# One of four one-hots of the matrix fill moves from GpSimd to two activations on ScalarE, and VectorE's sums stand two visits behind its one-hots

## The chip, the cores and the metric

One core of a Trainium2 chip runs one launch of the kernel. The metric is the device time of one execution in microseconds, as the median of several runs. A core has five engines with a queue of their own each: TensorE (PE; its weight loads are shown apart as PEld), VectorE (DVE), ScalarE (ACT), GpSimd (POOL) and SyncE (SP). They run side by side and wait for one another by semaphores. A DMA is issued by an engine's queue and then runs on the core's 16 DMA engines.

## The reference

A graph network of four layers on 3125 nodes of 32 numbers and 100000 edges, sorted by target node: an attention layer, a relational layer, a smoothing and three attention layers with batch normalisation, each with a layer norm behind it. The change touches the smoothing alone:

```python
w = edge_weight[:, None]
X = emb
for _ in range(num_layers):          # 3
    msgs = w * X[col]                # col = source node of an edge
    X = jax.ops.segment_sum(msgs, row, num_segments=n)   # row = target node
return X
```

## The kernel before

The smoothing multiplies three times by the same sparse matrix, so the kernel writes that matrix out once as a dense one in DRAM (`dense_d`, function `dense_fill`) and then uses it three times (`dense_layers`). Ahead of that, `dense_plan` works out the visits.

The edges lie in tiles of 128, one edge on each partition. The dense matrix is cut into windows of 8 target nodes. A window's rows are 128 pairs of (target in the window, low 4 bits of the source number), its 196 columns (`HIS`) the high bits of the source number. A visit is one tile of edges met with one window; there are 1176 of them (`VISITS`), taken four to a turn of the loop (`RING` = 4 slots, `u` = 0 to 3), so 294 turns. Turn `i`, slot `u` is visit `v` = 4i + u. One visit is:

- VectorE, line 2162: a one-hot of the key, times the edge's weight, 128x128, into slot `u` of `spots`.
- GpSimd, line 2184: a one-hot of the high source bits, 128x196, into slot `u` of `his`: the column of the visit's high numbers is compared with a row of counts (`hi_no`). Once a turn, line 2180 first copies the turn's four columns of numbers next to each other, and waits for that copy.
- TensorE, line 2195: the matmul of the two one-hots into PSUM, which adds up edges that meet in one cell. In f32 it is recorded as two weight loads and two matmuls. Line 2197 adds a matmul of constant bf16 data that nobody reads (the filler).
- VectorE, line 2155: the sum in slot `u` of `sums`: the PSUM result plus the previous slot's sum times `v_keep`, which is 1 where the window is the same as that of the visit before and 0 otherwise.
- SyncE (slots 0 and 2) and ScalarE (slots 1 and 3), line 2207: the store of a sum to `dense_d`. Line 2205 first loads the window's number from SBUF into a register (a value load), then the queue waits for the sum, then it issues the DMA.

Semaphores keep the order: `hot` counts VectorE's one-hots, `high` GpSimd's, `made` the matmuls, `summed` the sums, `stored0` to `stored3` landed stores. The one-hots of visit v and the matmul of v each need what visit v-4 left in their slot; a sum needs that the store of v-4 from its slot has landed. VectorE's queue holds the one-hot of v and then the sum of v-1. The loop is written out four visits long (`groups`, its branch is recorded at line 101); each engine runs its own copy of it. On SyncE and ScalarE the code above is all that their queues hold in this stage.

Of the kernel before, what the change touches and what calls it, by code (L numbers as in the profile page):

```python
# [28 lines left out]
ACT = mybir.ActivationFunctionType  # L29
# [10 lines left out]
RING = 4  # L40
# [7 lines left out]
HIS = -(-N // LOS)  # L48
# [40 lines left out]
def need(eng, sem, value):  # L89

    if not isinstance(value, int) or value > 0:
        eng.wait_ge(sem, value)

def groups(eng, body, turns=G // RING):

    for i in range(2):
        for u in range(RING):
            body(i, u)  # L100
    with eng.Fori(2, turns, 1) as i:
        for u in range(RING):
            body(i, u)
# [2028 lines left out]
def dense_fill(nc, m):  # L2132

    spots = m.one_hots[:, 0:RING * P].rearrange("p (n q) -> p n q", n=RING)
    at = RING * P
    his = m.one_hots[:, at:at + RING * HIS].rearrange("p (n h) -> p n h", n=RING)
    sums = m.big[:, 0:RING * HIS].rearrange("p (n h) -> p n h", n=RING)
    filler = m.iota_b[:, :].unsqueeze(1).to_broadcast([P, K, P])
    turns = VISITS // RING

    def before(u):
        return (u + RING - 1) % RING

    with ExitStack() as ctx:
        s = Stage(nc, "fill")
        block = ctx.enter_context(nc.Block())

        @block.vector
        def _(dve):
            def add(i, u):  # L2150
                v = i * RING + u
                dve.wait_ge(s("made"), v + 1)
                need(dve, s("summed"), v)
                need(dve, s(f"stored{u}"), 16 * i)
                nc.vector.scalar_tensor_tensor(out=sums[:, u, :], in0=sums[:, before(u), :],  # L2155
                                               scalar=m.v_keep[:, bass.ds(v, 1)], in1=m.ps[:, u, 0:HIS],
                                               op0=ALU.mult, op1=ALU.add).then_inc(s("summed"), 1)

            def body(i, u):
                v = i * RING + u  # L2160
                need(dve, s("made"), v - RING + 1)
                nc.vector.tensor_scalar(spots[:, u, :], m.iota_row[:, :], m.v_key[:, bass.ds(v, 1)],
                                        m.v_w[:, bass.ds(v, 1)], ALU.is_equal, ALU.mult).then_inc(s("hot"), 1)
                if u:
                    add(i, u - 1)
                elif not isinstance(i, int) or i:
                    add(i - 1, RING - 1)
            nc.vector.memset(sums[:, RING - 1, :], 0.0)
            groups(dve, body, turns)
            add(turns - 1, RING - 1)  # L2170

        @block.gpsimd
        def _(pool):
            numbers = m.lin[:, 0, 0:RING]

            def body(i, u):
                v = i * RING + u
                if not u:
                    need(pool, s("high"), v)
                    nc.gpsimd.tensor_copy(numbers, m.v_hi[:, bass.ds(v, RING)]).then_inc(s("numbers"), 1)  # L2180
                    pool.wait_ge(s("numbers"), i + 1)
                need(pool, s("made"), v - RING + 1)
                pool.sem_inc(s("place"), 1)
                nc.gpsimd.tensor_scalar(his[:, u, :], m.hi_no[:, :], numbers[:, u:u + 1], None, ALU.is_equal  # L2184
                                        ).then_inc(s("high"), 1)
            groups(pool, body, turns)

        @block.tensor
        def _(pe):
            def body(i, u):  # L2190
                v = i * RING + u
                pe.wait_ge(s("hot"), v + 1)
                pe.wait_ge(s("high"), v + 1)
                need(pe, s("summed"), v - RING + 1)
                nc.tensor.matmul(m.ps[:, u, 0:HIS], spots[:, u, :], his[:, u, :], start=True, stop=True  # L2195
                                 ).then_inc(s("made"), 1)
                nc.tensor.matmul(m.ps[:, RING + u, :], m.ident_b[:, :], filler, start=True, stop=True)
            groups(pe, body, turns)

        def store(eng, slots):  # L2200
            def body(i, u):
                if u not in slots:
                    return
                v = i * RING + u
                home = eng.value_load(m.v_home[0:1, bass.ds(v, 1)], min_val=0, max_val=NWIN + RING - 1)
                eng.wait_ge(s("summed"), v + 1)
                eng.dma_start(m.dense_d.rearrange("(w p) h -> w p h", p=P)[bass.ds(home, 1)].rearrange("a p h -> (a p) h"),
                              sums[:, u, :]).then_inc(s(f"stored{u}"), 16)
            groups(eng, body, turns)
            for u in slots:  # L2210
                eng.wait_ge(s(f"stored{u}"), 16 * turns)

        @block.sync
        def _(sp):
            store(sp, (0, 2))

        @block.scalar
        def _(act):
            store(act, (1, 3))

def dense_layers(nc, m):
# [384 lines left out]
```

## Time and profile before

| | before |
|---|---|
| median of 3 runs | 9029.54 us |
| lowest and highest | 9022.85 and 9043.28 us |
| the profiled execution | 9049.5 us |
| its span, first to last instruction | 9047.8 us |
| mean granted TensorE clock in the span | 0.919 |
| the fill, first copy of line 2180 to last matmul of line 2197 | 3059.4 to 4152.8 us |

### The profile page before, as it was taken

How to read it: one execution, taken by the hardware profiler on the slowest of the kernel's cores; microseconds unless marked ns; L12 is line 12 of the kernel's file. 1: busy time of each engine (PE TensorE's matmuls, PEld its weight loads, DVE VectorE, ACT ScalarE, POOL GpSimd, SP SyncE). 2: the span in 40 equal slices, each digit the busy share in tenths (PEclk: the TensorE clock that was granted, in tenths of full speed). 3: DMA queues.
4: the chain of work that ended last, by engine and by line, in shares of the span. 5: the costliest groups of instructions: out<-in, count | busy, mean ns of one | idle time of the engine just before them, and what ended most of it. 6: DMA issues, size and time to landing. Idle time of an engine off the chain costs nothing. (4 is left out here: it accounts for less than half of the span.)

```text
span 9047.8 us, 173792 instructions
## 1 busy us (share of the span) xinstructions
PE 7237.7 (80%) x30975; PEld 5443.4 (60%) x30976; DVE 6065.8 (67%) x11094; ACT 1220.5 (13%) x5089; POOL 5055.9 (56%) x5672
## 2 busy tenths in 40 slices
PE   0899969899999777775557888866788877788886
PEld 0899969878888433342234666653566655466664
DVE  1333346588886477772037899966889985789896
ACT  0222221100001000000011111111111112111111
POOL 0777740077664488883027776606767722777660
PEclk9999999899998899997668999978999996999998
DMA  9444446455553133336746777725777752677772
GB/s 42 104 119 122 119 107 186 141 146 155 153 152 102 55 108 108 108 108 243 288 109 189 213 206 205 204 69 156 202 209 211 210 148 84 187 209 206 205 203 72
DMA packets 1397364, 1394.65 MB, mean 154 GB/s; under 512 B 735957, under 2 KB 986574, under 8 KB 1396932
## 3 DMA queue, kind: packets, MB, share of 16 engines
q1 hardware_dynamic: 1013028, 763.94, 30.3%
q0 software_dynamic: 163424, 409.43, 18.2%
q10 hardware_dynamic: 220608, 217.80, 7.2%
q8 instruction: 120, 1.97, 0.1%
q14 instruction: 184, 1.51, 0.1%
HBM read 1068.57 MB, written 322.01 MB: 154 GB/s over the span
## 5 line engine op out<-in xcount | busy, mean ns | idle before, releaser
L668 POOL DMA_INDIRECT gx<-table_g,gi x2352 | 2517.3, 1070 | 1030.2 <-issue 680.4
L1646 PE MATMUL ps<-work,ohT 128*128 128x273 f32 x5280 | 1418.9, 413 | 317.3 <-DVE work L1374 164.0
L1628 PE MATMUL ps<-rows,oh 128*128 x5280 | 1365.1, 405 | 225.8 <-DMA oh<-hotT_d 136.8
L1646 PEld LDWEIGHTS ps<-work,ohT 128*128 128x128 f32 x5280 | 1031.4, 199 | 839.9 <-issue 560.6
L1628 PEld LDWEIGHTS ps<-rows,oh 128*128 128x128 f32 x5280 | 1049.2, 202 | 527.4 <-issue 361.1
L2184 POOL TENSOR_SCALAR oh<-gx,lin 128x196 f32<-128x196 f32 x1176 | 905.9, 785 | 81.7 <-POOL lin L2180 80.9
L668 POOL DMA_INDIRECT gx<-table_r,gi x784 | 743.3, 948 | 308.4 <-issue 194.3
L1631 PE MATMUL ps<-gx,ident 128*128 x1320 | 720.2, 628 | 238.4 <-POOLq L645 238.0
L1909 PE MATMUL ps<-work,oh 128*128 128x272 f32 x3520 | 861.9, 398 | 39.7 <-issue 25.5
L668 POOL DMA_INDIRECT gx<-table_t,gi x784 | 741.7, 946 | 267.1 <-issue 218.0
L2195 PE MATMUL ps<-oh 128*128 128x196 f32 x2352 | 680.3, 371 | 228.5 <-POOL oh L2184 202.2
L1374 DVE TENSOR_TENSOR work<-spare,big 128x1024 f32<-128x1024 f32 (+1 forms) x660 | 804.9, 1220 | 60.6 <-DMA spare<-max_g 53.9
L555 POOL MEMSET spare<- 1x3200 f32 x5 | 13.8, 2756 | 1477.8 <-POOLq L2522 467.2
L1339 DVE TENSOR_REDUCE lg<-work 128x32 f32<-128x1056 f32 x660 | 821.5, 1245 | 0.0
L1909 PEld LDWEIGHTS ps<-work,oh 128*128 128x128 f32 x3520 | 652.5, 190 | 177.0 <-issue 49.1
L2195 PEld LDWEIGHTS ps<-oh 128*128 128x128 f32 x2352 | 350.9, 188 | 658.0 <-DVE big L2155 481.4
L1357 DVE TENSOR_TENSOR work<-gx,ps 128x512 f32<-128x512 f32 x660 | 452.6, 686 | 421.8 <-PE ps L1631 401.6
L2155 DVE SCALAR_TENSOR_TENSOR big<-big,gx,ps 128x196 f32<-128x196 f32 x1176 | 492.2, 419 | 240.9 <-PE ps L2195 220.0
L1851 DVE TENSOR_TENSOR work<-ps,gx 128x2048 f32<-128x2048 f32 x220 | 504.1, 2291 | 7.6
L907 PE MATMUL ps<-rows,ohT 128*128 x1760 | 419.0, 402 | 51.8 <-ACT ohT L852 27.2
L1631 PEld LDWEIGHTS ps<-gx,ident 128*128 128x128 f32 x1320 | 244.7, 198 | 345.1 <-issue 316.9
L1358 DVE SCALAR_TENSOR_TENSOR work<-ps,att 128x512 f32<-128x512 f32 x660 | 451.2, 684 | 0.0
(333 smaller groups left out, 9356.0 us busy)
## 6 DMA issues: line engine op xcount, KB each, us to landing
oh<-hotT_d SPq DMA_DIRECT2D x660, 256.0 KB, 3.2
ohT<-hot_d SPq DMA_DIRECT2D x660, 256.0 KB
dense_d<-big SPq DMA_DIRECT2D x588, 98.0 KB
dense_d<-big ACTq DMA_DIRECT2D x588, 98.0 KB
hotT_d<-ohT SPq DMA_DIRECT2D x220, 256.0 KB
hot_d<-oh ACTq DMA_DIRECT2D x220, 256.0 KB, 2.0
oh<-hot_d SPq DMA_DIRECT2D x220, 256.0 KB
ohT<-hotT_d SPq DMA_DIRECT2D x220, 256.0 KB
```

The costliest lines, as they stand in the source:

```text
L668: pool.indirect_dma_start(m.gx[:, u, k, 0:w], None, table, bass.IndirectOffsetOnAxis(m.gi[:, odd, u * K + k:u * K + k + 1].bitcast(U32), 0 ...
L1339: nc.vector.tensor_reduce(m.lg[:, u, :], prod(u % 2).rearrange("p k h c -> p (k h) c"), AX.X, ALU.add).then_inc(s("logits"), 1)
L1357: nc.vector.tensor_tensor(tiles[:, 0:far], x[:, 0:far], z[:, 0:far], ALU.add).then_inc(s("summed"), 1)
L1374: nc.vector.tensor_tensor(rhs(u % 2)[:, :, 0:cols].rearrange("p k (h c) -> p k h c", h=heads), p, x, ALU.mult).then_inc(s("rhs"), 1)
L1628: ins = nc.tensor.matmul(to[:, k * cols:(k + 1) * cols], m.oh[:, u, k, :], rows, start=not near or k == far, stop=not near)
L1631: ins = nc.tensor.matmul(to[:, far * cols:K * cols].rearrange("p (k c) -> p k c", k=NEAR), m.ident[:, :], rows_at(m, eg)[:, far:K, 0:cols] ...
L1646: ins = nc.tensor.matmul(sums(half), m.ohT[:, half, k * P:(k + 1) * P], rhs(half)[:, k, :], start=(k == 0), stop=(k == K - 1))
L1851: nc.vector.tensor_tensor(rhs(half)[:, :, 0:NBASE * D].rearrange("p k (b c) -> p k b c", b=NBASE), scales[:, half, :, :].unsqueeze(3).to_b ...
L1909: ins = nc.tensor.matmul(m.psA[:, half, n * 512:n * 512 + ACC1 // 2], m.oh[:, slot, k, :], rhs(half)[:, k, n * ACC1 // 2:(n + 1) * ACC1 // 2],
L2155: nc.vector.scalar_tensor_tensor(out=sums[:, u, :], in0=sums[:, before(u), :], scalar=m.v_keep[:, bass.ds(v, 1)], in1=m.ps[:, u, 0:HIS], o ...
L2184: nc.gpsimd.tensor_scalar(his[:, u, :], m.hi_no[:, :], numbers[:, u:u + 1], None, ALU.is_equal).then_inc(s("high"), 1)
L2195: nc.tensor.matmul(m.ps[:, u, 0:HIS], spots[:, u, :], his[:, u, :], start=True, stop=True).then_inc(s("made"), 1)
```

## The change

In the last slot of each turn (u = 3) the one-hot of the high bits is no longer made by GpSimd but by ScalarE: Square of (number - count) into a spare tile, then Relu of (1 - that), which is 1 where they are equal and 0 elsewhere. Both run at the head of ScalarE's turn, ahead of its two stores, with a semaphore between them and one (`high_act`) to TensorE. GpSimd makes three one-hots a turn. On VectorE the sum that stands behind the one-hot of visit v is that of v-2 instead of v-1.

```diff
@@ VectorE
-                if u:
-                    add(i, u - 1)
+                if u > 1:
+                    add(i, u - 2)
                 elif not isinstance(i, int) or i:
-                    add(i - 1, RING - 1)
+                    add(i - 1, RING - 2 + u)
             nc.vector.memset(sums[:, RING - 1, :], 0.0)
             groups(dve, body, turns)
+            add(turns - 1, RING - 2)
             add(turns - 1, RING - 1)
@@ GpSimd
                 if not u:
-                    need(pool, s("high"), v)
+                    need(pool, s("high"), (RING - 1) * i)
                     nc.gpsimd.tensor_copy(numbers, m.v_hi[:, bass.ds(v, RING)]).then_inc(s("numbers"), 1)
                     pool.wait_ge(s("numbers"), i + 1)
+                if u == RING - 1:
+                    return
@@ TensorE
-                pe.wait_ge(s("high"), v + 1)
+                if u == RING - 1:
+                    pe.wait_ge(s("high_act"), i + 1)
+                else:
+                    pe.wait_ge(s("high"), (RING - 1) * i + u + 1)
@@ stores
-        def store(eng, slots):
+        def store(eng, slots, also=None):
             def body(i, u):
+                if also is not None:
+                    also(i, u)
                 if u not in slots:
                     return
@@ ScalarE
-            store(act, (1, 3))
+            apart = m.work[:, 0, 0:HIS]
+
+            def high(i, u):
+                if u:
+                    return
+                v = i * RING + RING - 1
+                need(act, s("high_act"), i)
+                nc.scalar.activation(apart, m.hi_no[:, :], ACT.Square, bias=m.v_hi[:, bass.ds(v, 1)], scale=-1.0
+                                     ).then_inc(s("apart"), 1)
+                need(act, s("made"), v - RING + 1)
+                act.wait_ge(s("apart"), i + 1)
+                nc.scalar.activation(his[:, RING - 1, :], apart, ACT.Relu, bias=m.ones[:, 0:1], scale=-1.0
+                                     ).then_inc(s("high_act"), 1)
+            store(act, (1, 3), high)
```

## Rows read from the trace of the kernel before

**Rows 1.** The page's first line: span and instructions.

```profile
span 9047.8 us, 173792 instructions
```

**Rows 2.** Busy time in 200 us of the fill; then TensorE's clock, DMA share.

```profile
core 0: us, PE busy (x) PEld busy (x) DVE busy (x) ACT busy (x) POOL busy (x), PEclk, DMA share, GB/s
3600.00:3800.00 200.00, 158.97 (x648) 80.09 (x648) 148.85 (x431) 0.00 (x0) 175.74 (x270) 1.00 0.33 108
```

**Rows 3.** Waits from 3100 to 4100 us: total, times, longest.

```profile
PEld ps L2195 <- DVE big L2155: 443.7, 538, 1.1
...
PE ps L2195 <- POOL oh L2184: 184.5, 269, 0.7
```

**Rows 4.** Timeline of GpSimd over one turn: start, duration, instruction, idle before.

```profile
3602.14 0.19 POOL L2180 COPY lin<-big 128x4 f32 x1 [0.17 <-POOL oh L2184]
3602.61 3.08 POOL L2184 TENSOR_SCALAR oh<-gx,lin 128x196 f32<-128x196 f32 x4 [0.28 <-POOL lin L2180]
3605.86 0.19 POOL L2180 COPY lin<-big 128x4 f32 x1 [0.17 <-POOL oh L2184]
```

**Rows 5.** Timeline of VectorE in the same turn.

```profile
3602.29 0.42 DVE L2155 SCALAR_TENSOR_TENSOR big<-big,gx,ps 128x196 f32<-128x196 f32 x1 [0.22 <-PE ps L2195]
3602.84 0.34 DVE L2162 TENSOR_SCALAR oh<-iota_row,big 128x128 f32<-128x128 f32 x1
3603.26 0.42 DVE L2155 SCALAR_TENSOR_TENSOR big<-big,gx,ps 128x196 f32<-128x196 f32 x1
3603.59 0.34 DVE L2162 TENSOR_SCALAR oh<-iota_row,big 128x128 f32<-128x128 f32 x1
3604.46 0.42 DVE L2155 SCALAR_TENSOR_TENSOR big<-big,gx,ps 128x196 f32<-128x196 f32 x1 [0.53 <-PE ps L2195]
```

**Rows 6.** Timelines of TensorE's weight loads and matmuls in the same turn.

```profile
3603.62 0.30 PEld L2195 LDWEIGHTS ps<-oh 128*128 128x128 f32 x2 [1.12 <-DVE big L2155]
...
3605.26 0.59 PE L2195 MATMUL ps<-oh 128*128 128x196 f32 x2
3605.69 0.38 PE L2197 MATMUL ps<-iota_b,ident_b 128*128 128x512 bf16 x1
3605.91 0.53 PE L2195 MATMUL ps<-oh 128*128 128x196 f32 x2
```

**Rows 7.** ScalarE's sequencer, same turn: durations in ns, first and last start; issues.

```profile
L2205 ACTq TENSOR_LOAD <-gx x2: 288/382/476, 3602.4 to 3604.5; - x2
L2206 ACTq ALU_OP  x2: 35/35/35, 3603.0 to 3605.3; - x2
L2207 ACTq FUSED_REGOPS  x2: 37/37/37, 3603.7 to 3605.6; - x2
L2207 ACTq DMA_DIRECT2D dense_d<-big x2: 344/344/344, 3603.8 to 3605.7; - x2
...
3603.83 0.34 ACTq L2207 DMA_DIRECT2D dense_d<-big  x1
...
3605.69 0.34 ACTq L2207 DMA_DIRECT2D dense_d<-big  x1
```

**Rows 8.** ScalarE's activations over the span: busy us, mean ns; a table load.

```profile
L2418 ACT ACTIVATE small<-small 128x200 f32<-128x200 f32 x3 | 1.1, 369 | 13.7 <-DVEq L2393 13.7
L631 ACT ACTIVATE line<-line,eps 128x25 f32<-128x25 f32 x4 | 1.3, 316 | 36.2 <-DVEq L623 36.2
L1885 ACT ACTIVATE a<-a 128x4 f32<-128x4 f32 x220 | 45.2, 205 | 981.8 <-DVE a L1834 981.8
...
L1888 ACT ACT_TABLE_LOAD  x1: 1283/1283/1283, 1813.3 to 1813.3; - x1
```

**Rows 9.** ScalarE in the relational walk, 2204.5 to 2205.2 us: timeline, then sequencer.

```profile
2204.53 0.21 ACT L1885 ACTIVATE a<-a 128x4 f32<-128x4 f32 x1 [4.36 <-DVE a L1834]
2204.77 0.20 ACT L1888 ACTIVATE a<-a 128x4 f32<-128x4 f32 x1
...
L101 ACTq ALU_OP  x1: 35/35/35, 2204.8 to 2204.8; - x1
```

**Rows 10.** ScalarE in an attention walk, from 5602.5 us: copies, and a value load.

```profile
5603.05 0.19 ACT L1571 COPY work<-first_t 128x4 f32<-128x4 f32 x1
...
L684 ACTq TENSOR_LOAD <-eg_i x1: 306/306/306, 5602.7 to 5602.7; - x1
```

**Rows 11.** A store on ScalarE's queue: count, KB each, median us to landing.

```profile
hot_d<-oh ACTq DMA_DIRECT2D x220, 256.0 KB, 2.0
```

## Prediction

> **What bounds the kernel now.** I read the page first, for the span [rows 1]: 9047.8 us between the first and last instruction, inside an execution of 9049.5 us. Only one stage is touched, the matrix fill, so I read that stage alone. From its start near 3059 us to its end near 4153 us it makes 294 turns of four visits; nothing else runs beside it, so a microsecond taken from it is a microsecond of the kernel.
>
> The windows view comes next [rows 2]: in 200 us GpSimd is busy 176, TensorE 159, VectorE 149, ScalarE 0, with TensorE's clock granted in full (1.00, the 2.4 GHz level). No engine is busy throughout, so shares alone don't name the bound. The waits view then misleads: most of it is weight loads waiting for VectorE's sum [rows 3]. That is only the last semaphore seen; the matmul right behind the longest of these loads is put down to GpSimd's one-hot.
>
> GpSimd's timeline settles it [rows 4]. The copy of four numbers starts at 3602.14 and again at 3605.86: a turn of 3.72 us. It is full: copy and hand-over 0.47 (3602.14 to 3602.61), four one-hots 3.08, and 0.17 until the next copy. None of its gaps is a wait for another engine. GpSimd sets the pace: 294 x 3.72 = 1094 us, the stage's length.
>
> **What comes after GpSimd.** The floors of the other engines, per turn:
> - GpSimd with three one-hots: 0.47 + 3/4 of 3.08 + 0.17 = 2.95.
> - VectorE, from its undisturbed steps [rows 5]: sum to next one-hot 0.33 (3603.26 to 3603.59), and the same back; one step across the loop's branch takes 0.55 (3602.29 to 3602.84) and the one behind it 0.42. Six steps of 0.33, one of 0.55, one of 0.42: 2.95.
> - TensorE [rows 6]: matmul to filler 0.43 (3605.26 to 3605.69), filler to next matmul 0.22; four times 0.65 is 2.60.
> - ScalarE's own queue, which the busy table shows as 0 because issuing is not counted. This one decides.
>
> **ScalarE's queue, part by part.** It issues the stores of slots 1 and 3. One turn of it [rows 7]: at 3603.0 the address work ends (an operation of 35 ns), the queue waits for VectorE's sum, and goes on at 3603.7; at 3605.3 it waits again, until 3605.6. The rows give tenths; the store's DMA instruction starts at 3603.83 and 3605.69, 0.13 behind the register operation that opens it, so the waits end near 3603.70 and 3605.56. They last about 0.67 and 0.23 to 0.27: 0.94 together with the larger. The remaining 3.72 - 0.94 = 2.78 us of the turn are work: two stores with their DMA instruction of 344 ns each, two value loads of 288 and 476 ns with the address arithmetic around them, and the branch. So the cover for new work on this queue is 0.94 us at today's turn and, for a turn of 2.95, only 0.17.
>
> What is added to it, per turn:
> - Square, 128x196 with a per-partition bias. Nearest row [rows 8]: 128x200 without such a bias takes 369 ns. The bias: 128x4 takes 205, so an element costs (369-205)/196 = 0.84 ns and 128x25 would take 223; with a bias column it took 316, so 93 more. Square: 369 - 3 + 93 = 0.46 us. Bounds: 0.37 (the bias costs nothing) and 0.55 (an address from a register costs that much again).
> - The wait between the two activations. The same pattern stands in the relational walk [rows 9]: an activation of 0.21 at 2204.53, the next, which waits for it by a semaphore, at 2204.77: 0.03 after the end. The sequencer's next operation (the loop's, at 2204.8) starts only when the second activation does, so the queue stands for the whole of Square, but not for Relu.
> - Address arithmetic ahead of Square: between one register operation of some 0.05 and four of them, 0.05 to 0.20; I take 0.13, the opening of a store [rows 7].
> - Relu itself: 0 on the queue, if the value load behind it runs beside it. It should [rows 10]: a value load starts at 5602.7, while the three copies ahead of it only run until 5603.24. Without this cover it costs 0.46.
>
> Sum: 0.46 + 0.03 + 0.13 = 0.62, so the queue's work is 2.78 + 0.62 = 3.40 us a turn. That is above 2.95, and below 3.72. ScalarE becomes the bound.
>
> The second way round this loop agrees: Relu 0.46; from a one-hot's end to the weight load at most 0.24 (GpSimd's first one-hot ends at 3602.61 + 0.77 = 3603.38, the load starts at 3603.62, [rows 4, 6]), or nothing; from there to VectorE's sum 0.84 (3604.46) [rows 5]; the sum 0.42. That is 1.7 to 2.0 from Relu to the release of the store of slot 3. The queue itself needs from Relu to that point a value load with its arithmetic twice and a store once, some 1.9 to 2.0. Neither adds to the other by more than 0.1.
>
> What is queued behind: the store of slot 1 now waits behind Square and Relu, leaves up to a microsecond after its sum, and must land before VectorE's sum of the same slot one turn later. The nearest landing is 2.0 us, for a larger store of this queue [rows 11]; a larger transfer bounds it from above, roughly. Issued 0.8 to 1.0 after Relu's start it lands by 3.0; the sum would start near 0.46 + 0.15 + 0.84 + 4 x 0.33 = 2.8. A delay of 0.2 is made good before slot 3's sum, since VectorE has 3.40 - 2.95 = 0.45 in hand. SyncE's stores, slots 0 and 2, are issued as before.
>
> **The other parts.** GpSimd loses a quarter of its one-hots: 0.77 us a turn, all of it off the bound. VectorE's sums two visits behind: the same instructions in another order. A sum of visit v-4 still stands ahead of the one-hot of v on the queue, so no matmul waits longer; what goes is VectorE's stall of 0.53 [rows 5], worth nothing while another engine sets the pace. Its cost if the cover is gone is none that I find. PE only swaps one semaphore. The extra sum at the end is the one that the lag left over.
>
> **How the numbers follow.** 3.72 - 3.40 = 0.32 us a turn, times 294 = 94 us: 9049.5 becomes 8955. The median of the runs shown, 9029.5, is 20 us (0.2%) below the profiled one; the forecast for a median is 9029.5 - 94 = 8935. Bounds of this case: Square 0.37, arithmetic 0.05, the slow value load as fast as the other (-0.19, it may owe its 476 ns to its place behind the branch): 3.72 - (2.78 + 0.45 - 0.19) = 0.68, 200 us, 8830; Square 0.55, arithmetic 0.20, both ways round adding 0.1: 3.66, 18 us, 9012.
>
> **The rivals.**
> - GpSimd or VectorE keeps the pace at 2.95. This needs ScalarE's sequencer to run ahead of the wait for Square, so that 0.49 falls away: 2.91. A load that passed waiting copies speaks for it [rows 10], the very pattern that held the sequencer against [rows 9]. It gives 0.77 x 294 = 226 us: 8803. Chance 0.14.
> - Slower: the value load can't run beside Relu. Then 0.46 more, 3.86 a turn, 0.14 x 294 = 41 us: 9071. It decides from 0.94 us of added work on. The load beside running copies speaks against [rows 10]; but there the copies were of 32 columns and less. Chance 0.10.
> - No change: Square and the arithmetic at their upper ends and a store of slot 1 landing late together eat the cover, 3.66 to 3.78: 9012 to 9047. Chance 0.08.
> - Two table loads a turn, if Square and Relu don't lie in one table: 2 x 1.283 [rows 8] more, 5.97, some 660 us: 9690. The relational walk's pair of functions, Relu among them, took one load for 220 rounds, which speaks against; no row has Square. Chance 0.03. The Trainium skill, "ScalarE: Activation LUTs", section "Table sets: the hidden batching unit", states the rule: a switch between functions of different sets costs a load, and cheap functions lie in every set as filler. By its first half this change would be ruined; by its second, which the walk's one load bears out for Relu, it costs one load at most.
>
> The forecast keeps 0.65. Faster by over 0.2% (18 us, about what a measurement of this kernel can tell): 0.64 of it and 0.14, so 0.78; within it 0.09; slower 0.13. The range for 8 in 10 reaches from the first rival to the middle of the no-change case, 8800 to 9030; the forecast alone spans 8830 to 9012.
>
> **What would show it.** Right: no row of GpSimd idle for the copy alone; the turn, from one copy to the next, near 3.4; matmuls of slot 3 waiting for ScalarE; Square near 0.46 and 0.03 between it and Relu; ScalarE's queue at the sum's wait without standing. Wrong: a turn of 2.95 with ScalarE's queue still waiting for sums (the sequencer ran ahead), a value load that starts at Relu's end, table loads inside the loop, or VectorE waiting for a store of slot 1.

## The result, and the profile after

The changed kernel takes 8937.19 us (median of four runs, 8929.97 to 8943.33), the kernel before beside it 9026.19 (9018.47 to 9043.28): a ratio of 0.99, with a 95% interval of 0.9881 to 0.9918. The forecast was 8935. The profiled execution took 8932.94 us, against the 9049.5 of before.

The first readings are the span, the windows, and GpSimd's copy, of which there is one in each turn, 294 in all. First the kernel before, its copy alone; then the page's first line of after, the windows (columns as in [rows 2]) and the copy. Of a copy's row the last two times before the semicolon are the first and the last start.

```profile
L2180 POOL COPY lin<-big x294: 185/188/190, 3059.4 to 4148.7; 128x4 f32 x146, 128x4 f32<-128x4 f32 x1
```

```profile
span 8931.2 us, 174961 instructions
...
3600.00:3800.00 200.00, 153.77 (x714) 97.55 (x715) 175.44 (x478) 54.69 (x120) 148.19 (x239) 1.00 0.36 119
...
L2181 POOL COPY lin<-big x294: 185/188/292, 3049.4 to 4030.9; 128x4 f32 x146, 128x4 f32<-128x4 f32 x1
```

Last start minus first, over 293: a turn takes 3.718 us before and 3.350 after. That is 0.368 x 293 = 108 us of the 117 us between the two profiled executions. Another 10 us lie ahead of the fill (first copy at 3059.4 and 3049.4), where nothing was edited; in the runs below the first copy stands anywhere from 3031.1 to 3061.3, so they are spread between runs. From the last copy to the end of the span it is 4899.1 and 4900.3 us. The medians differ by 89 us; the profiled execution of before stands 23 us above the median of its runs.

In the windows, GpSimd falls from 176 to 148 of 200 us and no longer leads; VectorE rises to 175; TensorE's clock is granted in full (1.00), as before. Whom does everyone wait for now? The waits view of after, 3100 to 3900 us (239 turns):

```profile
ACT work L2234 <- DVE big L2155: 574.7, 239, 2.6
PEld ps L2201 <- ACT oh L2238: 287.3, 239, 1.4
PE ps L2201 <- ACT oh L2238: 173.9, 230, 1.0
POOL oh L2187 <- PE ps L2201: 162.9, 239, 0.9
...
DVE big L2155 <- DMA dense_d<-big: 13.2, 31, 0.7
DVE big L2155 <- PE ps L2201: 12.5, 63, 0.3
```

TensorE's weight loads wait 1.20 us a turn for ScalarE's one-hot (287.3/239), and in the same stretch its matmuls wait 0.73 (173.9/239; the two overlap and are not added up). GpSimd stands 0.68 a turn ahead of its first one-hot, of which 0.28 is its own hand-over [rows 4]; the other 0.40 is the difference between 3.35 and its floor of 2.95. VectorE hardly waits for a matmul (12.5), and its one-hots have become longer (last section); that it doesn't set this turn is shown further down, where it does the same work in 2.98. So TensorE, and through it GpSimd, waits for ScalarE, and the first line, that Square (L2234) waits for VectorE's sum, is the last semaphore on ScalarE's queue and not Square's own wait. The queue shows this. ScalarE's timeline over one turn (ACTq is its sequencer), and then the sequencer's own operations from 3501.9 to 3505.3:

```profile
3502.12 0.46 ACT L2234 ACTIVATE work<-gx,big 128x196 f32<-128x196 f32 x1 [2.53 <-DVE big L2155]
3502.61 0.46 ACT L2238 ACTIVATE oh<-work,ones 128x196 f32<-128x196 f32 x1
3503.48 1.54 ACTq L2215 DMA_DIRECT2D dense_d<-big  x2
3505.46 0.46 ACT L2234 ACTIVATE work<-gx,big 128x196 f32<-128x196 f32 x1 [2.40 <-DVE big L2155]
...
L2213 ACTq TENSOR_LOAD <-gx x2: 288/308/328, 3502.7 to 3503.9; - x2
...
L2214 ACTq ALU_OP  x2: 35/35/35, 3503.3 to 3504.5; - x2
...
L2215 ACTq FUSED_REGOPS  x2: 42/42/43, 3503.3 to 3504.5; - x2
```

The turn adds up without a wait: Square to Relu 0.49, Relu to the first store's issue 0.87, from there to the end of the second issue 1.54, and on to the next Square 0.44, together 3.34. Before, the address work ended at 3603.0 and the register operation behind it, which opens the store, began at 3603.7 [rows 7]. Here the two start in the same tenth at both stores (3503.3, 3504.5): the sums are made when the queue comes to them. That of slot 3 is so by little: in VectorE's timeline it ends at 3504.28, about 0.3 before its store opens, so the way round by Relu, matmul and sum is almost as long as the queue. And the value load starts at 3502.7, while Relu runs from 3502.61 to 3503.07.

### The profile page after: what moved, and what is told of

Its sections match the earlier page's. It is cut to its first block and busy times, and to the rows that moved or that the text cites. A ratio compares the mean times of both kernels' runs of the same rounds, so it can differ in the third digit from the quotient of the medians.

```text
span 8931.2 us, 174961 instructions
## 1 busy us (share of the span) xinstructions
PE 7125.5 (80%) x30975; PEld 5471.4 (61%) x30976; DVE 6112.4 (68%) x11094; ACT 1490.5 (17%) x5677; POOL 4821.8 (54%) x5378
## 5 line engine op out<-in xcount | busy, mean ns | idle before, releaser
L2201 PE MATMUL ps<-oh 128*128 128x196 f32 x2352 | 646.7, 357 | 224.7 <-ACT oh L2238 212.7
L2187 POOL TENSOR_SCALAR oh<-gx,lin 128x196 f32<-128x196 f32 x882 | 673.3, 780 | 199.6 <-PE ps L2201 198.9
L2201 PEld LDWEIGHTS ps<-oh 128*128 128x128 f32 x2352 | 394.1, 189 | 509.5 <-ACT oh L2238 350.3
L1561 ACT COPY big<-gx 128x128 f32 (+1 forms) x660 | 197.5, 299 | 1739.1 <-DVE work L1374 1738.8
L2162 DVE TENSOR_SCALAR oh<-iota_row,big 128x128 f32<-128x128 f32 x1176 | 460.1, 391 | 38.4
```

## The experiments

Two theories stand against each other in nearly all of them: that ScalarE's queue, as a sum of its pieces, sets the turn; and that something else does (the two activations' data path, VectorE, the way round through TensorE). "Turn" is worked out from the copy's row as above. A single run stands beside several runs of the kernel before.

### The lag alone, on the kernel before

```diff
-                if u:
-                    add(i, u - 1)
+                if u > 1:
+                    add(i, u - 2)
                 elif not isinstance(i, int) or i:
-                    add(i - 1, RING - 1)
+                    add(i - 1, RING - 2 + u)
...
+            add(turns - 1, RING - 2)
             add(turns - 1, RING - 1)
```

> The kernel before with VectorE's sums two visits behind its one-hots and nothing else; GpSimd still makes all four one-hots. Theory (GpSimd's full turn was the bound, the lag frees only a VectorE that waited anyway): the turn, from one copy of GpSimd to the next, stays at 3.72 us, the time within 0.2% of before. Rival (the lag is what gained): a turn near 3.35 us and some 90 us less.

Measured: 9028.86 us against 9014.52, ratio 1.0009 (0.9996 to 1.0021).

```profile
L2181 POOL COPY lin<-big x294: 183/255/258, 3048.7 to 4136.8; 128x4 f32 x146, 128x4 f32<-128x4 f32 x1
```

The turn is 3.714. By itself the lag gains nothing: GpSimd with four one-hots is full anyway.

### The one-hot's move alone, without the lag

The same lines the other way round, on the changed kernel.

> The changed kernel with VectorE's sums one visit behind again; ScalarE still makes one one-hot in four. Theory (ScalarE's queue sets the turn): 3.35 to 3.45 us a turn, the time between that of the changed kernel and 30 us more. Rival (VectorE's stall on the matmul just issued takes its place): 3.6 us or more, that is at least 75 us slower than the changed kernel.

Measured: 9038.65 against 9014.52, 1.0028 (1.0013 to 1.0042). The expectation missed: with the one-hot moved and the sums one visit behind, all of the gain is gone. Its copy's row and one turn of VectorE:

```profile
L2180 POOL COPY lin<-big x294: 184/188/190, 3039.0 to 4139.8; 128x4 f32 x146, 128x4 f32<-128x4 f32 x1
...
3499.40 0.36 DVE L2162 TENSOR_SCALAR oh<-iota_row,big 128x128 f32<-128x128 f32 x1
3499.82 0.42 DVE L2155 SCALAR_TENSOR_TENSOR big<-big,gx,ps 128x196 f32<-128x196 f32 x1
3500.15 0.34 DVE L2162 TENSOR_SCALAR oh<-iota_row,big 128x128 f32<-128x128 f32 x1
3500.82 0.42 DVE L2155 SCALAR_TENSOR_TENSOR big<-big,gx,ps 128x196 f32<-128x196 f32 x1 [0.33 <-PE ps L2200]
3501.16 0.48 DVE L2162 TENSOR_SCALAR oh<-iota_row,big 128x128 f32<-128x128 f32 x1
...
3502.60 0.42 DVE L2155 SCALAR_TENSOR_TENSOR big<-big,gx,ps 128x196 f32<-128x196 f32 x1 [0.47 <-PE ps L2200]
3503.16 0.36 DVE L2162 TENSOR_SCALAR oh<-iota_row,big 128x128 f32<-128x128 f32 x1
```

The turn, 3.757, is a way round between VectorE and TensorE. With the sums one visit behind, the sum at 3500.82 belongs to the one-hot of 3499.40, 1.42 later; the next one-hot follows it by 0.34; that one's sum comes 1.44 behind it, at 3502.60; and the next one-hot across the loop's branch 0.56 behind that. 1.42 + 0.34 + 1.44 + 0.56 = 3.76. The two stalls, 0.33 and 0.47, are what this adds to VectorE's own 2.95. Neither GpSimd nor ScalarE holds it: in the waits of this kernel from 3100 to 3900 us TensorE's name no other engine than VectorE, and GpSimd stands 1.08 us a turn for matmuls (229.4/213). In the kernel before VectorE stood for matmuls nearly as long, 160.9/215 = 0.75 a turn; here it is 172.3/213 = 0.81. From 3100 to 3900 us, before and then this kernel:

```profile
DVE big L2155 <- PE ps L2195: 160.9, 431, 0.5
```

```profile
DVE big L2155 <- PE ps L2200: 172.3, 426, 0.5
```

So once GpSimd has room, a second bound holds the turn at 3.76, about the height of GpSimd's 3.72. That it stood as high in the kernel before is inferred: the 0.75 there is what 2.95 of work leaves of a turn of 3.72, whatever sets that turn. Neither part of the change gains anything alone; each takes away one of two bounds of about one height.

### One value load more on ScalarE's queue

```diff
             def high(i, u):
+                if u == 2:
+                    act.value_load(m.v_home[0:1, bass.ds(i * RING + u, 1)], ...)
```

> The changed kernel with one more value load on ScalarE's queue in slot 2, whose value nobody uses: a load of 0.29, its address arithmetic of 0.15 and the small operations around them, 0.6 us of the sequencer's time and nothing of the data path's. Theory (the queue is full, it waits for nothing): the whole of it is added, the turn goes from 3.35 to 3.9 to 4.0 us, the time up by 160 to 190 us. Rival (the way round by Relu, matmul, sum and store sets the turn and the queue has room): at most 0.35 us of it shows, 100 us or less.

Measured (one run): 9091.26 against 9014.52.

```profile
L2181 POOL COPY lin<-big x294: 183/186/293, 3031.1 to 4198.2; 128x4 f32 x146, 128x4 f32<-128x4 f32 x1
```

The turn is 3.983, longer by 0.63: the load with its arithmetic is added whole. The queue is full.

### One Relu more

```diff
+                nc.scalar.activation(m.work[:, 1, 0:HIS], m.hi_no[:, :], ACT.Relu, bias=m.ones[:, 0:1], scale=-1.0)
```

> The changed kernel with a third activation of 128x196 behind Relu on ScalarE, into a tile that nobody reads, waiting for nothing. Theory (what counts is how long the queue stands; the value load runs beside an activation that nobody waits for): the turn grows by 0 to 0.1 us, the time by 30 us at most. Rival (ScalarE's data path counts): 0.36 to 0.46 us a turn, 105 to 135 us.

Measured (one run): 8942.86.

```profile
L2181 POOL COPY lin<-big x294: 183/186/293, 3050.1 to 4045.2; 128x4 f32 x146, 128x4 f32<-128x4 f32 x1
```

The turn is 3.396: 0.05 more for an activation that takes 0.46. Even the 0.05 may be no more than what differs between runs, since a run below that takes work off VectorE has 3.397. What counts on ScalarE is what its sequencer stands for, not what the data path does. With the row of the value load at 3502.7 this also closes the rival of a load that can't run beside Relu.

### Two loads more in the kernel before

```diff
                 if u not in slots:
+                    if slots == (1, 3):
+                        eng.value_load(m.v_home[0:1, bass.ds(i * RING + u, 1)], ...)
                     return
```

> The kernel before with two value loads more on ScalarE's queue, in slots 0 and 2, whose values nobody uses, about 0.62 us each: no activation, all four one-hots on GpSimd, sums one visit behind. It measures the cover by itself. Theory (0.90 to 0.97 us a turn are free): 1.25 less the cover shows, a turn of 4.0 to 4.1 us, 85 to 110 us more than before. Rival (the stores issued later cost VectorE as well): above 4.2. Rival (the queue has more room than the rows show): 3.72 to 3.85.

Measured (one run): 9148.45 against 9039.37.

```profile
L2180 POOL COPY lin<-big x294: 183/186/294, 3061.3 to 4245.4; 128x4 f32 x146, 128x4 f32<-128x4 f32 x1
```

The turn is 4.041, 0.32 more than 3.718. Two loads at the 0.63 of the run above are 1.26 of work, so 0.94 of it was hidden: the idle time that the prediction had read from the queue of before. (The queue is full here: at both stores of the turn from 3602.5 us the address work starts at 3604.0 and 3605.8, and the operation that opens the store at 3604.1 and 3605.9.)

### Getting the stand for Square back

Between Square and Relu the queue stands for 0.46. Three kernels put something else there. In the first it is the value load of slot 1's store:

```diff
+                if not u:
+                    ... # Square of this turn
+                    homes[1] = home_of(act, v + 1)
+                    ... # Relu of this turn
+                if u == 1:
+                    send(act, homes[1], v, u)
```

> The changed kernel with the value load for the store of slot 1 moved from behind Relu to between Square and Relu, so that the sequencer does it while Square runs. Theory (ScalarE's queue sets the turn, 0.49 us of it standing for Square): the queue's work falls from 3.35 to some 2.9 us, and then the way round by Relu, matmul, sum and the store of slot 3 holds at 3.1 to 3.25, since Relu now starts 0.1 us later: 30 to 75 us less than the changed kernel. Rival (the order on the queue does not matter, VectorE's loop is at its end): 3.3 to 3.35 us a turn, no difference.

Measured: 8934.43 against 9039.37, 0.9898 (0.9868 to 0.9929).

```profile
L2181 POOL COPY lin<-big x294: 185/188/189, 3051.5 to 4034.5; 128x4 f32 x146, 128x4 f32<-128x4 f32 x1
...
3501.50 0.46 ACT L2237 ACTIVATE work<-gx,big 128x196 f32<-128x196 f32 x1 [2.17 <-DVE big L2155]
3502.23 0.46 ACT L2242 ACTIVATE oh<-work,ones 128x196 f32<-128x196 f32 x1 [0.28 <-ACT work L2237]
...
L2210 ACTq ALU_OP  x3: 35/35/35, 3500.1 to 3503.4; - x3
...
L2211 ACTq FUSED_REGOPS  x3: 43/43/43, 3500.6 to 3503.9; - x3
```

The expectation missed: the turn is 3.355, as in after. The load does cover Square, but the queue now stands about half a microsecond for the sum of slot 3 (3500.1 to 3500.6, 3503.4 to 3503.9), and Relu starts 0.28 after Square's end, since the load in between is longer than Square. This is the second way round of the prediction: from Relu (3502.23) to slot 3's store (3503.9) 1.67, the store and the branch until the next Square (3504.86 in the same timeline) 0.96, Square to Relu 0.73, together 3.36. Square lies on this way too, so work put behind it gains nothing as long as Square itself waits for that store.

In the second, Square and Relu of the next turn both go ahead of slot 3's store, with that store's value load between them (here and in the third, the lines that start the first turn and end the last are left out):

```diff
+                if u == 3:
+                    square(i + 1)
+                    home = home_of(act, v)
+                    relu(i + 1)
+                    send(act, home, v, u)
```

> The changed kernel with Square and Relu of the next turn put ahead of the store of slot 3, and that store's value load between the two. Relu then waits for the matmul of slot 3, not for its sum and the store behind it. Theory: the queue's work falls to some 2.9 us, the way round by Relu and matmul is 1.2 us, so neither binds; the turn falls to the floors of the others, 2.95 (GpSimd, VectorE) to 3.1 (SyncE's queue, 3.0 by the trace of the changed kernel): 70 to 115 us less than the changed kernel. Rival (as for the run before): 3.3 to 3.35.

Measured: 8934.66 against 9039.37, 0.9897 (0.9866 to 0.9928); turn 3.374. It missed as well. The value loads of this kernel and, second, of after, from 3200 to 3900 us (shortest, median, longest in ns):

```profile
L2181 POOL COPY lin<-big x294: 185/188/292, 3047.8 to 4036.4; 128x4 f32 x146, 128x4 f32<-128x4 f32 x1
...
L2207 ACTq TENSOR_LOAD <-gx x414: 469/498/542, 3200.0 to 3898.4; - x138
...
L2207 SPq TENSOR_LOAD <-gx x414: 275/466/587, 3200.1 to 3898.8; - x138
```

```profile
L2213 SPq TENSOR_LOAD <-gx x418: 274/349/572, 3199.6 to 3898.6; - x140
L2213 ACTq TENSOR_LOAD <-gx x417: 284/290/500, 3201.2 to 3898.9; - x139
```

Each of ScalarE's loads takes 0.2 longer, 0.4 a turn, about what the order had given back, and the queue is full again: at both stores of the turn from 3602.0 us the operation that opens the store starts in the same tenth as the address work or the next (3602.0 and 3602.1, 3603.7 and 3603.7). Why they are longer is open: in this order they mostly run while SyncE's loads do, but the few that didn't were as long.

In the third, Square of the next turn goes between the value load and the store of slot 3, and Relu stays alone at the head of its turn:

```diff
+                if not u:
+                    relu(i)
+                if u == 1:
+                    send(act, home_of(act, v), v, u)
+                if u == 3:
+                    home = home_of(act, v)
+                    square(i + 1)
+                    send(act, home, v, u)
```

> The changed kernel with Square of the next turn put between the value load and the store of slot 3, and Relu alone left at the head of the turn; the value loads stay where they were. The queue no longer stands for Square: 3.35 - 0.49 + 0.1 = 2.9 to 3.0 us of work; the way round by Relu, matmul, sum, store of slot 3 and branch loses Square too and falls to some 2.6. Theory (these two set the turn): 3.0 to 3.15 us a turn, at the floors of the other engines and of SyncE's queue, 60 to 105 us less than the changed kernel. Rival (VectorE, which in the trace of the changed kernel waits for little, is at its end as well): 3.25 to 3.35 us, 30 us at most.

Measured: 8811.4 against 9013.25, 0.9778 (0.9761 to 0.9794): faster than both kernels. The copy's row, ScalarE and then GpSimd over one turn:

```profile
L2181 POOL COPY lin<-big x294: 185/188/271, 3047.6 to 3920.7; 128x4 f32 x146, 128x4 f32<-128x4 f32 x1
...
3500.99 0.46 ACT L2233 ACTIVATE work<-gx,big 128x196 f32<-128x196 f32 x1 [1.54 <-DVE big L2155]
3501.21 0.34 ACTq L2211 DMA_DIRECT2D dense_d<-big  x1
3501.97 0.46 ACT L2239 ACTIVATE oh<-work,ones 128x196 f32<-128x196 f32 x1 [0.52 <-PE ps L2201]
3502.84 0.34 ACTq L2211 DMA_DIRECT2D dense_d<-big  x1
3503.96 0.46 ACT L2233 ACTIVATE work<-gx,big 128x196 f32<-128x196 f32 x1 [1.54 <-DVE big L2155]
...
3500.51 0.19 POOL L2181 COPY lin<-big 128x4 f32 x1 [0.18 <-POOL oh L2187]
3500.98 2.27 POOL L2187 TENSOR_SCALAR oh<-gx,lin 128x196 f32<-128x196 f32 x3 [0.28 <-PE ps L2201]
3503.43 0.20 POOL L2181 COPY lin<-big 128x4 f32 x1 [0.18 <-POOL oh L2187]
```

The interval lies wholly below that of the change. The store of slot 3 is issued at 3501.21, while Square runs, and when Relu's turn comes at 3501.97, Square has been over for 0.52. The turn is 2.980. GpSimd is full again: 0.47 from copy to one-hots, 2.27, 0.18, 2.92 in this turn, with the same 0.28 of hand-over as in [rows 4]; from 3100 to 3800 us it stands 0.29 a turn there ((57.3 + 12.0)/235), so little else. This is the floor that the prediction gave it, and close to the time of its first rival, 8803, reached in another way. But ScalarE's queue is full as well. From Square to the store of slot 3 it takes 0.22, to Relu 0.76, to the store of slot 1 0.87 (as in after, without a wait) and to the next Square 1.12: 2.97, and at both stores the operation that opens the store starts 0.1 behind the address work (3501.1 behind 3501.0, 3502.7 behind 3502.6). TensorE's weight loads still wait for its one-hot in every turn; from 3100 to 3800 us (235 turns):

```profile
PEld ps L2201 <- ACT oh L2239: 179.8, 235, 0.9
```

GpSimd and ScalarE's queue thus stand at the same height, and VectorE waits for matmuls only 0.9 us from 3100 to 3900. Which of them holds the 2.98 no run separates.

### Is VectorE next?

```diff
-                nc.vector.tensor_scalar(spots[:, u, :], m.iota_row[:, :], ...
+                nc.vector.tensor_scalar(spots[:, u, 0:P // 2], m.iota_row[:, 0:P // 2], ...
```

On the changed kernel, and on the one with Square early:

> The changed kernel with VectorE's one-hots made in 64 of their 128 columns (the other half keeps what lay there before, so these cells of the matrix are left out of the computation): VectorE is relieved of some 0.05 to 0.07 us a one-hot, 0.2 to 0.3 us a turn. Theory (ScalarE's queue is full): the turn stays at 3.30 to 3.35. Rival (VectorE sets the turn): 3.05 to 3.15, 60 us less or more.

> Both edits of the two runs before: Square early and VectorE's one-hots in 64 of 128 columns (half of the matrix's cells left out). It tells what is next once ScalarE is out of the way. If VectorE is: 0.1 to 0.3 us a turn less than with Square early alone. If SyncE's queue (3.0 us of work) or GpSimd (2.95) is: the same turn, within 0.05.

Measured (one run each): 8928.66 with a turn of 3.397, and 8816.97 with 2.984. VectorE's one-hots from 3100 to 3900 us (busy us, mean ns), in after and in the first of the two:

```profile
L2162 DVE TENSOR_SCALAR oh<-iota_row,big 128x128 f32<-128x128 f32 x955 | 373.8, 391 | 31.8
```

```profile
L2162 DVE TENSOR_SCALAR oh<-iota_row,big 128x64 f32<-128x64 f32 x941 | 341.9, 363 | 31.0
```

Half the columns shorten the instruction only from 391 to 363 ns, 0.11 us a turn. Neither turn got shorter. For the changed kernel the run with Square early says more: there VectorE does all its work in 2.98 a turn, so it isn't what holds 3.35. For the kernel with Square early so small a relief is weak evidence that VectorE isn't next.

### Square early, without the lag

The lag undone as above, on the kernel with Square early.

> The kernel with Square early, and VectorE's sums one visit behind again. It asks what held the run without the lag at 3.76 us a turn. Theory (a way round between VectorE and TensorE alone: the one-hot releases the matmul, its end 0.74 to 0.84 us later the sum, and the next one-hot stands behind that sum on VectorE's queue; in that run's trace VectorE's own 2.95 us and two stalls of 0.33 and 0.47 make 3.75): freeing ScalarE changes nothing, 3.65 to 3.76 us a turn, within 0.5% of before. Rival (the late Relu of that run caused the stalls): 2.98 to 3.4.

Measured: 9042.76 against 8998.78, 1.0047 (1.0031 to 1.0062).

```profile
L2180 POOL COPY lin<-big x294: 183/186/188, 3038.0 to 4137.3; 128x4 f32 x146, 128x4 f32<-128x4 f32 x1
```

The turn is 3.752, that of the changed kernel without the lag, though Square is off the head of ScalarE's queue and GpSimd has three one-hots: without the lag, VectorE and TensorE alone hold the turn there. GpSimd stands 1.08 us a turn for matmuls (200.8 us in 186 turns, 3100 to 3800 us).

## Why the prediction was right, and where it was not

- **GpSimd full before, with a floor of 2.95 after.** Right: it now stands 0.40 a turn, and with Square off the head of ScalarE's queue the turn falls to 2.98, where GpSimd waits for little but its own hand-over.
- **ScalarE's queue becomes the bound.** Right, shown from both sides: a load more is added whole (0.63), a Relu more is not (0.05), and with Square taken off the turn's path it is 2.98. The cover of 0.94 in the kernel before agrees with the one run that has two loads more.
- **The sum, 3.40.** Measured 3.35. Square at 0.46 and the gap of 0.03 came out to the hundredth. Two terms were off and partly cancel. The slow value load of 476 ns [rows 7] is gone (288 and 328 now, 0.15 less), as the lower bound had allowed. But the address arithmetic was too small at 0.13: from the end of the last issue to Square it takes 0.44, where before it took 0.33 to the next load (3604.17 to 3604.5), and 0.1 more lies between Relu's start and its load (3502.61 to 3502.7), 0.2 in all. So the added net work is 3.35 - 2.78 = 0.57 and not 0.62, and the pieces, 0.49 + 0.2 - 0.15, give 0.54. That the median meets the forecast within 2 us is partly luck: the fill fell by 108 us and not 94, and the spread of the other stages and between runs hides the difference.
- **The lag "worth nothing while another engine sets the pace".** True of the kernel before, and the step that misled: VectorE's floor of 2.95 was given without its stalls, which holds only with the lag. The prediction booked the whole gain to GpSimd's lost one-hot and nowhere priced the change without the lag; that is 3.75 and no gain. The stall that it took to be off the path [rows 5] belongs to a second bound of about GpSimd's height. The forecast held because the change brings the lag with it.
- **The second way round, 1.7 to 2.0 from Relu to slot 3's store.** Right in size: 1.7 where the queue no longer hides it, and there it is the bound.
- **The store of slot 1 leaves late, at little cost.** Right: VectorE stood for a landing 31 times in 239 turns, 13.2 us in all.
- **The rivals.** The sequencer doesn't run ahead of the wait for Square (0.49 from Square to Relu, and only then the load). The value load runs beside Relu. No table load lies in the fill: after has ten in the whole span, as many as before. The Trainium skill, "ScalarE: Activation LUTs", section "Table sets: the hidden batching unit", has cheap functions in every set; by that no load was due for Relu, and the trace, which shows none for Square either, agrees.

The fill's 0.37 a turn is 108 us in the profiled pair, 19 more than lie between the medians. That is within what the start of the fill (30 us between the runs here) and the runs of one kernel (25 us for the one before) spread over; no run shows another cause.

## What to carry to other kernels

An engine that issues stores can be full while its busy column shows 0: add up its queue, loads, address arithmetic, issues and branch, before giving it work, and count of an activation what the sequencer stands for. Before a gain is booked to one engine's relief, work out the turn of each part of the change without the other; two bounds of one height look like one bound and a harmless stall. Of two dependent activations the first went best, here, one store earlier, where nothing waited for it; the same pair moved in other ways gained nothing.

## What the runs showed of the chip that was not expected

- A value load on ScalarE's queue takes 0.28 to 0.31 us in most places, but 476 ns as the first behind the loop's branch [rows 7]; with two activations between branch and load both loads of the turn lie at 288 and 328. With another order of the same instructions every one of ScalarE's took 0.47 to 0.54, and the cause of that is open.
- VectorE's one-hot lengthens from the 342 ns of before (mean over 3100 to 4100 us) to 391 in after with unchanged shape, and halving its columns saves only 28. ScalarE's activations aren't needed for it: with the lag alone it is 454 (3100 to 3900 us), with the one-hot's move alone 380. The cause is open.
